# A state-space scan rebuilt: convolution in PSUM, the causal mask as a 16-bit product, another order of the steps

## The diff under test

The program keeps its phases, its units, its items and its results; in `mamba_scan` nearly every stage is touched.

- The convolution is summed in PSUM. There are two tiles pX, for items in turn. ScalarE copies the projection into pre, and then scales it in place in PSUM by the last tap's weight and adds the bias (an Identity with two per-partition operands). VectorE adds the other three taps: the first two write PSUM, the third writes acc. pre now holds two chunks side by side, an odd one behind an even one, so the three columns of history need no copy in an even-to-odd step; for an odd chunk ScalarE copies the last three columns straight to the front. VectorE's first tap and its copy of history go away.
- The causal mask moves to TensorE. The sums for the decays are one product of 512 columns with gt as the weights (before: four of 128 with ma as the weights), and a second product, in 16 bits, of the identity with the tile far adds -1e30 where a token comes later, so that Exp gives zero there. The masked GT and its semaphore go away, and M reads the product of C and B straight from PSUM.
- The state is updated in place, by four operations of 64 columns that read H, its decay and pS; Hd goes away.
- GpSimd's three products become one of 768 columns with a tile of three coefficients (coef), filled in `mamba_inputs`.
- The output's transposes and its projection share the PSUM tile pO and one semaphore.
- The turned rows (front and the copy xB) run one unit ahead of before, and first in their engines' steps; xB has four tiles. Items run seven units ahead. The Silus stand in the second step of a chunk, and not in the third.

The core of the diff:

```diff
-        pre = sb("pre", [P, CONV_CHUNKS, NB, HIST + P])
+        pre = sb("pre", [P, CONV_CHUNKS, NB, HIST + 2 * P])
-        pX = ps("pX", [P, NB, P])
-        pP = ps("pP", [P, 512])
+        pX = [ps(f"pX{i}", [P, NB, P]) for i in range(2)]
-        ITEMS_AHEAD, MA_AHEAD, DECAY_AHEAD = NB + 2, 2, 1
+        ITEMS_AHEAD, MA_AHEAD, DECAY_AHEAD, FRONT_AHEAD = NB + 3, 2, 1, 1
             def in_proj(item):
-                pe.wait_ge(pre_ready, index(item))
+                pe.wait_ge(conv_tap, less(index(item), 1) * HIST)
...
             def decays(unit):
-                for h in range(SSM_HEADS):
-                    t = nc.tensor.matmul(pD[:, h, :], ma[:, k, h, :], sh.le[:], start=True, stop=True)
-                t.then_inc(decay_psum, 1)
+                nc.tensor.matmul(pD[:], sh.gt[:], ma[:, k, :, :], start=True, stop=False)
+                nc.tensor.matmul(pD[:], sh.ident_bf[:], far[:].unsqueeze(1).broadcast_to([P, SSM_HEADS, P]), start=False,
+                                 stop=True).then_inc(decay_psum, 1)
...
-                for stage, d in ((back, -BACK), (in_proj, ITEMS_AHEAD), (front, 0), (decays, DECAY_AHEAD),
-                                 (out_transpose, -TURNED), (out_proj, -PROJECTED)):
+                for stage, d in ((front, FRONT_AHEAD), (in_proj, ITEMS_AHEAD), (back, -BACK), (decays, DECAY_AHEAD)):
                     if exists(at(unit, d)):
                         stage(at(unit, d))
+                if exists(at(unit, -TURNED)) or exists(at(unit, -PROJECTED)):
+                    outputs(unit)
...
             def pre_copy(item):
-                nc.scalar.copy(pre[:, m, :, HIST:], pX[:]).then_inc(pre_ready, 1)
+                if odd:
+                    act.wait_ge(hist_clear, 1)
+                    nc.scalar.copy(pre[:, m, :, 0:HIST], pX[m % 2][:, :, P - HIST:])
+                nc.scalar.copy(pre[:, m, :, HIST + odd * P:HIST + (odd + 1) * P], pX[m % 2][:]).then_inc(pre_ready, 1)
+                act.wait_ge(pre_ready, j + 1)
+                nc.scalar.activation(pX[m % 2][:], pX[m % 2][:], ACT.Identity, scale=sh.conv_w[:, m, TAPS - 1:],
+                                     bias=sh.conv_b[:, m:m + 1]).then_inc(first_tap, 1)
...
-                if b == 2 and known(n, 0, CHUNKS - 1):
+                if b == 1 and known(n, 0, CHUNKS - 1):
                     silu(n + 1, 1 - s)
...
             def tap(k):
-                        op = nc.vector.scalar_tensor_tensor(acc[:, m, :, :], src, w, acc[:, m, :, :], ALU.mult, ALU.add)
+                    out = pX[m % 2][:]
+                    if k == HIST:
+                        dve.wait_ge(xs_ready, less(j, CONV_CHUNKS - 1))
+                        out = acc[:, m, :, :]
+                    nc.vector.scalar_tensor_tensor(out, src, sh.conv_w[:, m, TAPS - 1 - k:TAPS - k], pX[m % 2][:], ALU.mult,
+                                                   ALU.add).then_inc(conv_tap, 1)
...
             def next_state(unit):
-                nc.vector.tensor_tensor(H[:, b, :, :], Hd[:, k, :, :], heads(pS[:, 0:D_INNER]), ALU.add).then_inc(h_ready, 1)
+                for h in range(SSM_HEADS):
+                    t = nc.vector.scalar_tensor_tensor(H[:, b, h, :], H[:, b, h, :],
+                                                       kept[:, b, ds(n, 1), h:h + 1].rearrange("p a h -> p (a h)"),
+                                                       heads(pS[:, 0:D_INNER])[:, h, :], ALU.mult, ALU.add)
+                t.then_inc(h_ready, 1)
...
             def scaled(unit):
-                nc.gpsimd.tensor_tensor(xdt[:, k, :, :], x, scalars(sh.dt, b, n), ALU.mult).then_inc(xscaled, 1)
-                nc.gpsimd.tensor_tensor(xw[:, k, :, :], x, scalars(sh.w_state, b, n), ALU.mult).then_inc(xscaled, 1)
-                nc.gpsimd.tensor_tensor(xD[:, k, :, :], x, spread(sh.Dskip[:], HEADDIM), ALU.mult).then_inc(xscaled, 1)
+                nc.gpsimd.tensor_tensor(xf[:, k, :, :, :], x, spread(form.rearrange("p a f h -> p (a f) h"), HEADDIM),
+                                        ALU.mult).then_inc(xscaled, 1)
```

More of the change, by code:

```diff
@@ L30 @@
 HIST = TAPS - 1
+XS_FORMS = 3
 class Shared:
@@ L418, in front @@
                 pe.wait_ge(xB_ready, less(q, 1))
-                pe.wait_ge(gt_ready, less(q, 1))
+                pe.wait_ge(m_ready, less(q, 1))
                 for m in range(3):
@@ L443, in back, with outputs @@
                                  stop=True).then_inc(y_psum, 1)
-                pe.wait_ge(xscaled, q * 3 + 2)
                 pe.wait_ge(h_ready, q + NB)
-                nc.tensor.matmul(pS[:, 0:D_INNER], xB[:, k, D_INNER:], xw[:, k, :, :], start=True,
+                nc.tensor.matmul(pS[:, 0:D_INNER], xB[:, b, D_INNER:], xw[:, k, :, :], start=True,
                                  stop=True).then_inc(state_psum, 1)
-            def out_transpose(unit):
-                q, k = index(unit), unit[1] % 2
-                pe.wait_ge(y4_ready, q + 1)
+            def outputs(unit):
+                turn, project = exists(at(unit, -TURNED)), exists(at(unit, -PROJECTED))
+                q = index(at(unit, -TURNED))
+                k = at(unit, -TURNED)[1] % 2
@@ L452, in out_transpose @@
                 pe.wait_ge(yT_ready, q)
-                for m in range(2):
-                    t = nc.tensor.transpose(pO[:, m * P:(m + 1) * P],
-                                            y4[:, k, 2 * m:2 * m + 2, :].rearrange("p h e -> p (h e)"),
-                                            sh.ident[:])
-                t.then_inc(yT_psum, 1)
-            def out_proj(unit):
-                q, k = index(unit), unit[1] % 2
-                pe.wait_ge(yT_ready, q + 1)
-                pe.wait_ge(proj_ready, q)
-                for m in range(2):
-                    t = nc.tensor.matmul(pP[:, 0:D], yT[:, k, m * P:(m + 1) * P], Wn[:, m, :],
-                                         start=(m == 0), stop=(m == 1))
-                t.then_inc(proj_psum, 1)
+                if project:
+                    pe.wait_ge(proj_ready, less(q, 1))
@@ new lines, in outputs @@
+                if turn:
+                    pe.wait_ge(y4_ready, q + 1)
+                    for m in range(2):
+                        t = nc.tensor.transpose(pO[:, m * P:(m + 1) * P],
+                                                y4[:, k, 2 * m:2 * m + 2, :].rearrange("p h e -> p (h e)"),
+                                                sh.ident[:])
+                if project:
+                    for m in range(2):
+                        t = nc.tensor.matmul(pO[:, 2 * P:3 * P], yT[:, 1 - k, m * P:(m + 1) * P], Wn[:, m, :],
+                                             start=(m == 0), stop=(m == 1))
@@ L585, in causal @@
                 dve.wait_ge(xB_ready, q + 1)
-                dve.wait_ge(m_ready, less(q, 1))
-                nc.vector.tensor_tensor(GT[:, k, :], pT[k][:, 3 * P:4 * P], sh.le[:], ALU.mult).then_inc(gt_ready, 1)
-            def scores(unit):
-                q, k = index(unit), unit[1] % 2
-                dve.wait_ge(gt_ready, q + 1)
                 dve.wait_ge(decay_ready, q + 1)
@@ L620, in step @@
                 item = ITEMS_AHEAD - 1
-                for stage, d in ((tap(0), item), (decayed_state, 0), (tap(1), item), (from_state, -BACK), (tap(2), item),
-                                 (next_state, -BACK), (tap(3), item), (output, -BACK), (causal, 0), (history, item),
-                                 (scores, 0)):
+                for stage, d in ((tap(1), item), (scores, 0), (tap(2), item), (from_state, -BACK), (tap(3), item),
+                                 (output, -BACK), (next_state, -BACK)):
                     if exists(at(unit, d)):
                         stage(at(unit, d))
-            nc.vector.memset(pre[:, :, :, 0:HIST], 0.0).then_inc(hist_ready, CONV_CHUNKS)
+            nc.vector.memset(pre[:, :, :, 0:HIST], 0.0).then_inc(hist_clear, 1)
+            nc.vector.tensor_scalar(far[:], sh.gt[:], -FAR, None, ALU.mult).then_inc(far_ready, 1)
             nc.vector.memset(H[:], 0.0).then_inc(h_ready, NB)
@@ L632, in _ @@
                                         ALU.mult).then_inc(wn_ready, 1)
+            dve.wait_ge(hist_clear, 1)
             for j in range(ITEMS_AHEAD - 1):
-                for stage in (*(tap(k) for k in range(TAPS)), history):
-                    stage((j // NB, j % NB, 0))
+                for k in range(1, TAPS):
+                    tap(k)((j // NB, j % NB, j // NB % 2))
             steps(dve, step)
@@ L656, in gated @@
                 pool.wait_ge(y3_ready, q + 1)
-                pool.wait_ge(yT_psum, less(q, 1))
+                pool.wait_ge(out_psum, less(q, 1))
                 pool.wait_ge(sq_ready, less(q, 1))
```

119 lines of the change are left out of this document (55 added, 64 removed).

## What the kernel has to compute

```python
zxbcdt = jnp.einsum('bld,ed->ble', u, W_in)
z   = zxbcdt[..., :D_INNER]
xBC = zxbcdt[..., D_INNER:D_INNER + CONV_DIM]
dt  = zxbcdt[..., D_INNER + CONV_DIM:]
xBC = jax.nn.silu(_causal_depthwise_conv(xBC, conv_w, conv_b))   # 4 taps, 512 channels
x, Bm, Cm = xBC[..., :256], xBC[..., 256:384], xBC[..., 384:]   # x: 4 heads of 64
dt  = jax.nn.softplus(dt + dt_bias)
dA  = jnp.exp(dt * -jnp.exp(A_log))
h   = h * dA_t + dt_t * x_t[..., None] * B_t          # for each token
y_t = jnp.einsum('bhpn,bn->bhp', h, C_t)
y   = (y + D * x) * silu(z)
y   = y * lax.rsqrt(jnp.mean(y * y, -1) + EPS) * norm_w
out = jnp.einsum('ble,de->bld', y, W_out)
```

## Baseline

| | before |
|---|---|
| median of three runs | 1445.29 us (1442.61 to 1447.86) |
| the profiled execution | 1442.66 us |
| its span, first to last instruction | 1440.9 us |
| busy in the span: PE, PEld | 1157.6 us (80%), 828.7 us (58%) |
| busy in the span: DVE, ACT, POOL | 1050.5 us (73%), 837.8 us (58%), 636.4 us (44%) |
| the scan | from 54.6 to 302.8 us of the span |

### Its profile

One profiled execution on the slowest core, in us unless ns is written; L12 is line 12 of the kernel. 1 busy time (PEld: TensorE's weight loads), 2 busy tenths in 40 slices (PEclk: granted clock), 3 DMA queues, 4 the chain that ended last, 5 costly groups with the idle time before them and its releaser, 6 DMA issues. The chain is left out here.

```text
span 1440.9 us, 34846 instructions
## 1 busy us (share of the span) xinstructions
PE 1157.6 (80%) x9904; PEld 828.7 (58%) x9905; DVE 1050.5 (73%) x2300; ACT 837.8 (58%) x1983; POOL 636.4 (44%) x726
## 2 busy tenths in 40 slices
PE   4668777857699999555699898999999676999992
PEld 3356666745599999332233333333333556999991
DVE  4499988766566666576999898998991365666666
ACT  4454554443366666344188787877889433666661
POOL 0067777841477777310322212222222214777771
PEclk9688998877799999766599999999999887999996
DMA  4000000007011111295111212112110170111116
GB/s 111 0 1 2 0 0 1 1 30 248 13 48 51 51 49 51 65 277 189 25 25 34 41 26 48 25 34 40 26 26 3 34 245 13 50 51 51 49 51 187
DMA packets 80995, 81.92 MB, mean 57 GB/s; under 512 B 15890, under 2 KB 65682, under 8 KB 80886
## 3 DMA queue, kind: packets, MB, share of 16 engines
q1 hardware_dynamic: 64790, 55.35, 13.8%
q0 software_dynamic: 10240, 21.52, 5.1%
q10 hardware_dynamic: 5856, 3.67, 0.8%
HBM read 51.20 MB, written 29.23 MB: 56 GB/s over the span
## 5 line engine op out<-in xcount | busy, mean ns | idle before, releaser
L2103 DVE TENSOR_REDUCE ag_cand<-ag_pM 128x8 f32<-128x1024 f32 (+2 forms) x288 | 339.1, 1221 | 39.7 <-PE ag_pM L1922 19.9
L2059 ACT ACTIVATE ag_Pt<-ag_pS 128x512 f32<-128x512 f32 x576 | 309.6, 600 | 82.9 <-PE ag_pS L1948 76.6
L1948 PE MATMUL ag_pS<-a_q,a_k 51*128 51x512 bf16 (+3 forms) x768 | 188.4, 337 | 10.4 <-issue 9.3
L1922 PE MATMUL ag_pM<-a_k,a_q 48*128 48x128 bf16 (+3 forms) x1152 | 174.1, 291 | 21.9 <-DVE ag_cand L2103 10.6
L1988 PE MATMUL ag_pO<-ag_Pt,a_vg 128*32 128x256 f32 (+2 forms) x2304 | 180.9, 397 | 0.4 <-POOL ag_Pt L1877 0.4
L1877 POOL TENSOR_SCALAR_AFFINE_SELECT ag_Pt<-ag_Pt 128x512 f32<-128x512 f32 (+1 forms) x96 | 75.6, 789 | 230.8 <-ACT ag_Pt L2059 229.6
L710 POOL DMA_INDIRECT f_xg<-h_rows,f_source x152 | 147.5, 971 | 58.9 <-issue 36.5
L1948 PEld LDWEIGHTS ag_pS<-a_q,a_k 51*128 51x128 bf16 x768 | 56.7, 95 | 138.9 <-ACT ag_Pt L2059 113.2
L1376 DVE SCALAR_TENSOR_TENSOR f2e_act_r<-f2e_pA,f2e_w,f2e_gl 128x128 f32<-128x128 f32 x228 | 66.0, 345 | 37.5 <-ACT f2e_gl L1330 37.4
L1922 PEld LDWEIGHTS ag_pM<-a_k,a_q 48*128 48x128 bf16 x1152 | 65.2, 98 | 45.2 <-DVE ag_cand L2103 29.2
L1376 DVE SCALAR_TENSOR_TENSOR f1e_act_r<-f1e_pA,f1e_w,f1e_gl 128x128 f32<-128x128 f32 x228 | 66.0, 345 | 33.4 <-ACT f1e_gl L1330 33.4
(11 more groups left out here) (347 smaller groups left out, 2782.2 us busy)
## 6 DMA issues: line engine op xcount, KB each, us to landing
f_W<-in_We SPq DMA_DIRECT2D x8, 1152.0 KB, 10.8
qk_parts<-aq_part SPq DMA_DIRECT2D x14, 384.0 KB, 3.2
a_q<-qk_parts SPq DMA_DIRECT2D x28, 192.0 KB, 3.7
a_k<-qk_parts SPq DMA_DIRECT2D x28, 192.0 KB, 4.4
f_We<-in_We SPq DMA_DIRECT2D x8, 576.0 KB, 11.6
all_big<-results SPq DMA_DIRECT2D x16, 256.0 KB, 3.2
f2e_back<-results SPq DMA_DIRECT2D x16, 256.0 KB, 5.5
qk_parts<-aq_part SPq DMA_DIRECT2D x14, 256.0 KB, 3.5
```

What stands on the lines that cost most here:

```text
L1922: t = nc.tensor.matmul(pM[p][:, r, at * P:(at + count) * P], q[s][rows, j, qt * P:(qt + 1) * P], k[s][rows, j, first * P:(first + count) * ...
L1948: return nc.tensor.matmul(out[:, at * P:at * P + n], k[s][lanes, j, kt * P:(kt + 1) * P], q[s][lanes, j, tiles.start * P:tiles.stop * P], ...
L2059: nc.scalar.activation(Pt[u % UNIT_SLOTS][:, r, :], pS[slot][:], ACT.Exp, scale=SCALE).then_inc(s_taken, 1)
L2103: nc.vector.tensor_reduce(out, src, AX, ALU.max).then_inc(m_taken, 1)
```

## Expected

VectorE was taken as the bound, with TensorE next at 5.1 us a step; lead-in 28.0, loaded steps 122.4, slips 3.0, later steps 25.8, then 2.4 and 7.0 made 188.6 against 248.2 us, hence 1386 us, range 1373 to 1411.

## Timing with the edit

The kernel now needs 3.8% less time.

The changed kernel takes 1390.42 us (median of 4 runs, 1389.95 to 1391.65), the kernel before 1445.62 (1442.61 to 1447.86). The ratio is 0.9621, 95% interval 0.9602 to 0.964: 55 us less, where the prediction said 1386 us in a range of 1373 to 1411. The profiled execution took 1390.23 us, with a span of 1388.5.

The account below looks back on a forecast made before the run.

Parts of the forecast that it names:

- VectorE as the bound: In the scan before the change, VectorE sets the loaded step of 7.36 us; TensorE waits 47.5 us for its scores.
- VectorE after: VectorE's step in the changed scan: 3.8 us, up to 4.6 with a dearer state update; 6.2 with taps at 1.44.
- ScalarE and GpSimd: Their steps in the changed scan: ScalarE 3.9 to 4.6 us per unit, GpSimd 3.9 with its 768-column product at 1.4.
- TensorE: Its scan step grows by 0.18 from 4.96 to about 5.1 us (ends 4.9 and 5.4) and becomes the bound.
- rival one: In the scan TensorE keeps the loop's clock of 0.86, a step is 5.9 us, total 1410; chance 0.12.
- Chunk slip: At each chunk's Silus TensorE gets xB late, about 0.5 us (ends 0.3 and 1.5); six slips make 3.0 us.
- Lead-in: From the scan's start to the first product: 29.6 us, 3.3 later than before; ends -1 and +5.
- Drain: From the last product to the scan's end: 7.0 us, against 7.4 before.
- The sum: The whole scan takes 188.6 us against 248.2, 59.6 saved, which gives 1386 us against the median.
- Rivals two to four: ScalarE or VectorE sets the period, 1408 (0.11); slower from dear PSUM taps, 1482 (0.04); loop not loosened, 1445 (0.03).
- The change leaves the rest of the program alone, so only the stretch from 54.6 to 302.8 us counts: Outside the scan nothing changes; only the scan's 248.2 us enter the forecast.
- Rival two: In the loaded steps ScalarE or VectorE sets the period at some 6.0 us, total 1408; chance 0.11.

Follow-up runs that it names:

- thin_tap: Kernel before, with one of the convolution's four taps on VectorE cut to 16 of 512 columns: 1432.01 us (ratio 0.9941).
- thin_pool: Kernel before, with GpSimd's product with D cut to 2 of 64 columns per head: 1439.6 us (ratio 0.9954).
- dve_first: Changed kernel plus 32 idle instructions ahead of the scan (1381.07 us), with the first tap back on VectorE, in place in PSUM: 1376.84 us.
- pad32: Changed kernel with 32 instructions that do nothing (64 fulfilled waits) in TensorE's code ahead of the scan: 1381.07 us (ratio 0.9555).
- vec_more: Changed kernel with one more VectorE operation per unit, the scores' product made twice, 0.68 us each: 1396.35 us (ratio 0.9653).

## Review

### Why the prediction held, and where it didn't

- **VectorE as the bound.** Right in the main. It held the step, but not alone: thin_tap gave 0.40 us a step for 0.64 taken, as the two full taps, the decayed state and the scores grew longer, and thin_pool shortened VectorE's operations by taking work from GpSimd.
- **VectorE after.** Taps at 0.75 without stretch, as worked out. The step is 96.77 / 24 = 4.0 us for 3.8, the busy share 81% for about 75%; the state's four operations were mis-sized, 0.21 each behind the overlap for 0.15 (four start to end 0.85).
- **ScalarE and GpSimd.** Identity 0.750 for 0.79, step 101.63 / 24 = 4.2 inside 3.9 to 4.6; xf 1.47 for 1.4, step 90.03 / 24 = 3.75 for 3.9.
- **TensorE.** The decays at 0.86 and the mask at 0.21 came as stated. The step is 4.91 for 5.1. The term that was mis-sized is its start, 4.96: it runs from the first pass's start to the last one's end, and that end overlaps the next pass by 0.16 (144.41 + 0.61 = 145.02, the next start is 144.86), so from start to start it is 4.80. With the forecast 0.18 more, and 0.07 less from the product to the decays (1.83 before, behind a wait; 1.76 after), that is 4.91. The clock rose to 1.00, so rival one fell. By the rule of the Trainium skill that the prediction cites (TensorE: Matmul & The Clock Gate, section "A second HAM failure mode: psum-queue depth-cycling"), it would have stayed at 0.86; these rows differ, with TensorE idle for 1.3 of 118.8 us.
- **Chunk slip.** Six slips of 0.5 were forecast; measured in the loaded steps are five of 0.5 to 0.6 and one of 0.75, and a seventh chunk's Silus lengthen two steps without a projection, 4.75 and 4.71 for 4.05. The size came out by luck, as the step named the wrong thing as last: not xB, but the Exp, and the last tap behind it. dve_first shows that without ScalarE's first tap there is no slip in the loaded steps.
- **Lead-in.** First product 27.8 us after the scan's start for 29.6, so 1.6 later than before and not 3.3: inside the ends.
- **Drain.** 229.6 to 238.9 is 9.3 us where I said 7.0: one turned output, one projection and their copies per remaining unit follow each other there with waits of 1.07 to 1.35 us.
- **The sum.** Lead-in -1.8, first to last product 147.9 for 152.0 (-4.1), drain +2.3: the scan is 185.0 for 188.6. The -4.1 are mostly the step, 23 times 0.19, and the first two steps without outputs; the drain's error hid half of them.
- **"The change leaves the rest of the program alone, so only the stretch from 54.6 to 302.8 us counts".** This step failed. The attention gave back 9.8 us, and pad32 shows that it is the place of the loop in TensorE's code. Without it the time would have been 1381, 5 below the forecast; the two errors, 3.6 too careful and 9.8 not seen, partly hid each other. The 2.6 us added for the median, which lies only 0.2 above the profiled execution here, brought the forecast nearer by chance. That 1386 came within 5 us of 1390 is in part luck.
- **Rivals two to four.** No tap above 0.76 us in the loaded stretch, a step of 4.91, M waited for once, 0.4 us: none came. Rival two's mechanism is near all the same: in the slow steps VectorE and ScalarE set the time (vec_more), and dve_first has VectorE at 98.6% without being it.

### What to carry to other kernels

When two engines slow each other, the bound engine's time is partly the other's: with one operand in PSUM a tap costs 0.75 us for 1.08, and GpSimd's operations fall as well (1.72 to 1.47, 1.31 to 1.04). When work is moved one unit ahead, every producer in its chain has to move with it, here the Silus. And after any edit of a long program, compare the stages that were not touched: a loop whose code has merely moved cost some nine microseconds here, and 32 idle instructions ahead of it, where the engine had nothing to do, gave them back.
